# Longer first attention chain, windowed tile-number loads, spread scatters, and ScalarE rescaling of old sums

**Profiler page.** How to read it: one execution, slowest core, us unless ns; L and a number is a source line. 1 busy time by engine, 2 the same in 40 slices (tenths; PEclk the granted TensorE clock), 3 DMA queues, 4 the chain that set the end, 5 groups by cost and what they waited for, 6 DMA issues and landing times. The chain is left out here.

```text
span 10902.9 us, 161302 instructions
## 1 busy us (share of the span) xinstructions
PE 8534.5 (78%) x40291; PEld 6049.2 (55%) x40292; DVE 5603.5 (51%) x13842; ACT 3920.0 (36%) x12016; POOL 3774.2 (35%) x3838
## 2 busy tenths in 40 slices
PE   4876777765665267779997979799979988995899
PEld 2333444434554156348995658555655555663798
DVE  4426666656777521221115651477757676777111
ACT  0125555531111012111114543355545555553233
POOL 3663333304666154000004520255535545552000
PEclk9986776787777588768885559777667667776899
DMA  1053333341111242002211120133323333332000
GB/s 31 12 202 108 94 96 93 97 176 17 0 0 0 92 155 74 0 3 54 54 42 12 12 21 0 51 79 78 78 69 79 77 63 87 83 84 33 31 0 12
DMA packets 468487, 640.84 MB, mean 59 GB/s; under 512 B 250403, under 2 KB 369574, under 8 KB 455080
## 3 DMA queue, kind: packets, MB, share of 16 engines
q0 software_dynamic: 207360, 355.64, 15.3%
q1 hardware_dynamic: 260776, 281.81, 7.9%
HBM read 519.87 MB, written 117.31 MB: 58 GB/s over the span
## 5 line engine op out<-in xcount | busy, mean ns | idle before, releaser
L1434 POOL DMA_INDIRECT l3g_e_rows<-l3g_rows,l3g_e_records x1536 | 1490.5, 970 | 1236.0 <-PE l3g_e_sums L1505 795.5
L1505 PE MATMUL l3g_e_sums<-l3g_e_rows,l3g_e_one_hot 128*128 128x260 f32 x3072 | 1304.2, 599 | 23.4 <-DVE xn_all L1615 18.6
L1505 PEld LDWEIGHTS l3g_e_sums<-l3g_e_rows,l3g_e_one_hot 128*128 128x128 f32 x3072 | 877.4, 298 | 277.6 <-issue 66.3
L1575 DVE TENSOR_REDUCE l3g_e_block_max<-l3g_e_masked 128x2 f32<-128x1024 f32 x768 | 902.6, 1217 | 46.9 <-PE l3g_e_masked L1494 46.5
L2775 POOL DMA_INDIRECT l0g_edges_rows<-hgt_rows,l0g_edges_records x512 | 483.9, 945 | 902.2 <-PE l0g_edges_sums L2830 773.7
L457 POOL DMA_INDIRECT edge_counts<-l0f_experts_total,l0f_experts_idx x416 | 642.1, 1543 | 402.8 <-issue 243.7
L1543 ACT ACTIVATE l3g_e_rows<-l3g_e_rows 128x64 f32<-128x64 f32 x3072 | 775.1, 335 | 12.5
L1453 PEld LDWEIGHTS l3g_e_spread<-l3g_dst_max,l3g_e_one_hot_turned 128*128 128x128 f32 x3072 | 442.6, 222 | 314.9 <-issue 314.9
L1453 PE MATMUL l3g_e_spread<-l3g_dst_max,l3g_e_one_hot_turned 128*128 x3072 | 476.8, 282 | 117.4 <-DVEq L1599 95.0
L2911 ACT ACTIVATE l0g_edges_rows<-l0g_edges_rows 128x64 f32<-128x64 f32 x2048 | 500.6, 332 | 0.0
L1494 PE MATMUL l3g_e_masked<-l3g_e_codes_turned,row_codes 32*128 32x512 bf16 x1536 | 457.3, 419 | 31.3 <-DVE l3g_e_block_max L1575 30.7
(11 more groups left out here) (739 smaller groups left out, 18036.8 us busy)
## 6 DMA issues: line engine op xcount, KB each, us to landing
hgt_rows<-l0g_r_rows SPq DMA_DIRECT2D x25, 2064.0 KB
edge_counts<-l0g_ap_zeros SPq DMA_DIRECT2D x25, 1600.0 KB
l1g_deg_cnt<-edge_counts SPq DMA_DIRECT2D x25, 1600.0 KB
l1g_cnt<-edge_counts SPq DMA_DIRECT2D x25, 1600.0 KB
l2g_cnt<-edge_counts SPq DMA_DIRECT2D x25, 1600.0 KB
l3g_e_rows<-l3g_rows,l3g_e_records POOLq DMA_INDIRECT x1536
l3g_rows<-xn_all SPq DMA_DIRECT2D x15, 650.0 KB, 3.4
l3g_e_records<-edge_records SPq DMA_DIRECT2D x384, 24.0 KB, 1.9
```

The source lines that it names most:

```text
L1434: nc.gpsimd.indirect_dma_start(out=Gt[:, k, a, 0:ROW_W], out_offset=None, in_=S.table[:, :], in_offset=bass.IndirectOffsetOnAxis(ap=recs[: ...
L1505: ins = nc.tensor.matmul(po[:, 0:HF1], hot[:, k % ROWS4, a], Gt[:, k, a, 0:HF1], start=(a == 0), stop=(a == CHUNKS - 1))
L1575: nc.vector.tensor_reduce(tm[:, k % 2, 2 * half:2 * half + 2], pu[:, 2 * half:2 * half + 2, :], AX_X, ALU.max).then_inc(max_read, 1)
```

**Timings so far.**

| what | value |
|---|---|
| median of 3 runs | 10,899.7 us |
| the profiled execution, its own time | 10,904.91 us |
| its span in the profile | 10,902.9 us |
| PE busy | 8,534.5 us (78%) |
| VectorE (DVE) busy | 5,603.5 us (51%) |
| ScalarE (ACT) busy | 3,920.0 us (36%) |
| GpSimd (POOL) busy | 3,774.2 us (35%) |
| mean granted TensorE clock | 0.758 of full |

**Reference program.**

```python
# HGT (L0), per edge
score = sum(q_att[etype, col] * k[row], -1) * pri[etype] / sqrt(64)
ex = exp(score - segment_max(score, col)[col])
agg = segment_sum(ex / segment_sum(ex, col)[col] * v_msg[etype, row], col)
# GAT (L2's router and the three layers of L3), per edge
e = leaky_relu(al_s[src] + al_d[dst], 0.2)
ee = exp(e - segment_max(e, dst)[dst])
out = segment_sum(ee / (segment_sum(ee, dst)[dst] + 1e-16) * h[src], dst)
```

**Change tried.** Tile numbers are read for a window of blocks at once, without run-time bounds checks, and kept in registers. In the GAT loop ScalarE multiplies the old sums, and VectorE's `merge` only adds. In the HGT loop buffers are deeper and several steps of the chain run one block earlier. The scatters of edge records are distributed over more stages of L0.

```diff
+class Window:
+    def load(self):
+        if self.t is None:
+            self.t = self.nc.values_load_multi_w_load_instructions(
+                self.S.tile_of[0:1, ds(self.first, self.n)], engines=[self.eng.engine], min_val=0, max_val=T - 1,
+                skip_runtime_bounds_check_because="the sort writes only tile numbers from 0 to T - 1 there")[1]
+    def of(self, j):
+        def tile(o):
+            self.load()
+            return self.t[j - self.base + o]
+        return tile
+def each_block(nc, eng, S, before, ahead, one, ch=None, per=0):
...
+    with eng.Fori(0, GB - 2) as g:
...
+        w = Window(nc, eng, S, g * RING + (RING - 1), RING + 1 + far, RING - 1)
+        for k in range(RING):
+            one(g * RING + (RING + k), k, g + 1, RING, w.of(RING + k))
...
 # gat_edges, ScalarE
+                def rescale(i, k, t):
+                    a = S.acc[:, ds(t, 1)].rearrange("p a h f -> p (a h) f")
+                    act.wait_ge(corrected, i + 1)
+                    act.wait_ge(merged, i + 1)
+                    for h in range(HEADS):
+                        ins = nc.scalar.activation(a[:, h], a[:, h], ACT.Copy, scale=corr[:, k % ROWS4, h:h + 1])
+                    ins.then_inc(rescaled, 1)
...
+                    if live(at, -1):
+                        rescale(i - 1, (k - 1) % RING, tile(-1))
 # gat_edges, VectorE
-                def merge(i, k):
-                    t = tile(i)
+                def merge(i, k, t):
                     a = S.acc[:, ds(t, 1)].rearrange("p a h f -> p (a h) f")
-                    dve.wait_ge(corrected, i + 1)
-                    dve.wait_ge(merged, i + 1)
-                    ch.link(nc.vector.tensor_tensor(a, a, corr[:, k % ROWS4].unsqueeze(2).to_broadcast([P, HEADS, F + 1]),
-                                                    ALU.mult))
+                    dve.wait_ge(rescaled, i + 1)
                     dve.wait_ge(summed, i + 1 + RING)
...
 # hgt_edges, TensorE (one_hot, one_hot_turned, max_change, correction: 4 -> 8 slots; scores: 2 -> 4)
-                    if live(at, 1):
-                        spread_query(i + 1, (k + 1) % RING)
-                    if live(at, 2):
-                        make_hot(i + 2, (k + 2) % RING, at + 2 < 2)
-                    if live(at, 0):
-                        spread_maxima(i, k)
-                    if live(at, -1):
-                        add_up(i - 1, (k - 1) % RING, 0)
-                    if live(at, 1):
-                        turn_scores(i + 1, (k + 1) % RING, not live(at, 2))
-                    if live(at, -1):
-                        add_up(i - 1, (k - 1) % RING, 1)
                     if live(at, 1):
                         mask(i + 1, (k + 1) % RING, 0)
+                    if live(at, 2):
+                        spread_query(i + 2, (k + 2) % RING, tile(2))
+                    if live(at, 0):
+                        spread_maxima(i, k, tile(0))
                     if live(at, 3):
-                        turn_codes(i + 3, (k + 3) % RING, at + 3 < 1)
+                        make_hot(i + 3, (k + 3) % RING, at + 3 < 2)
+                    if live(at, -1):
+                        add_up(i - 1, (k - 1) % RING)
                     if live(at, 1):
                         mask(i + 1, (k + 1) % RING, 1)
+                    if live(at, 2):
+                        turn_scores(i + 2, (k + 2) % RING, not live(at, 3))
+                    if live(at, 4):
+                        turn_codes(i + 4, (k + 4) % RING, at + 4 < 1)
 # hgt_edges, VectorE: the new order of one step
-                        multiply(i + 1, (k + 1) % RING, uses(q, k, 1))
+                        take_max(i + 1, (k + 1) % RING, 0)
+                        t = tile(1)
                     if live(at, 0):
                         score(i, k)
+                    if live(at, 2):
+                        multiply(i + 2, (k + 2) % RING, uses(q, k, 2))
+                        add_and_split(i + 2, (k + 2) % RING)
+                    if live(at, -1):
+                        merge(i - 1, (k - 1) % RING, tile(-1))
                     if live(at, 1):
...
+                        take_max(i + 1, (k + 1) % RING, 1)
+                        raise_max(i + 1, (k + 1) % RING, t)
 # scatters, in l0_gnn and relation_rows
-            layernorm_T(nc, R, "l0g_ln", R.x, side=side, columns=32)
+            layernorm_T(nc, R, "l0g_ln", R.x, side=side, columns=33)
...
-                              A["L0_gnn_relation_pri"], v_t, S.table, side, -(-(side.EC - side.next) // T))
+                              A["L0_gnn_relation_pri"], v_t, S.table, side, side.EC - side.next)
-                    last = side.columns(columns, landed)
+                    last = side.columns(columns * (it + 1) // T - columns * it // T, landed)
```

More of the change, by code:

```diff
@@ L1326, in _, with __init__ @@
                 ch.link(nc.vector.memset(S.acc[:, :, :, F], 1.0))
+class Window:
+    def __init__(self, nc, eng, S, first, n, base=0):
+        self.nc, self.eng, self.S, self.first, self.n, self.base, self.t = nc, eng, S, first, n, base, None
+    def load(self):
[9 more added lines that the diff above has]
+def each_block(nc, eng, S, before, ahead, one, ch=None, per=0):
+    SC = S.SC
+    GB = SC // RING
+    far = ahead or 0
+    w = Window(nc, eng, S, 0, RING + far)
+    for i in range(-before, RING):
+        one(i, i % RING, i // RING, i, w.of(i))
+    with eng.Fori(0, GB - 2) as g:
+        if ch is not None:
+            ch.loop(g, RING * per)
+        w = Window(nc, eng, S, g * RING + (RING - 1), RING + 1 + far, RING - 1)
+        for k in range(RING):
+            one(g * RING + (RING + k), k, g + 1, RING, w.of(RING + k))
+    if ch is not None:
+        ch.end(GB - 2)
+    w = Window(nc, eng, S, SC - RING - 1, RING + 1, SC - RING - 1)
+    for i in range(SC - RING, SC + 1):
+        one(i, i % RING, i // RING, i, w.of(i))
 def gat_edges(nc, R, name, S, F):
@@ L1381, in gat_edges @@
         merged = st.sem("sums_merged")
+        rescaled = st.sem("sums_rescaled")
         pool_admitted = st.sem("pool_admitted")
@@ L1387, in gat_edges @@
         words = recs[:].bitcast(BF16)
[L1389 to L1401, removed]
         def live(at, off):
@@ L1444, in _, with spread_maxima @@
                 pe.sem_inc(summed, RING)
-                def spread_maxima(i, k):
-                    t = pe.value_load(S.tile_of[0:1, ds(i, 1)], min_val=0, max_val=T - 1)
+                def spread_maxima(i, k, t):
                     pe.wait_ge(hotT_kept, i + 1)
@@ L1507, in add_up, with one @@
                     ins.then_inc(summed, 1)
-                def one(i, k, q, at):
+                def one(i, k, q, at, tile):
                     if live(at, 0):
-                        spread_maxima(i, k)
+                        spread_maxima(i, k, tile(0))
                     if live(at, 3):
@@ L1520, in one @@
                         mask(i + 2, (k + 2) % RING)
-                block_steps(pe, one)
+                each_block(nc, pe, S, 4, 0, one)
             @block.scalar
             def _(act):
-                def one(i, k, q, at):
+                def rescale(i, k, t):
[5 more added lines that the diff above has]
+                    ins.then_inc(rescaled, 1)
+                def one(i, k, q, at, tile):
                     if live(at, 3):
@@ L1553, in one @@
                                              ).then_inc(corrected, 1)
-                block_steps(act, one)
+                    if live(at, -1):
+                        rescale(i - 1, (k - 1) % RING, tile(-1))
+                each_block(nc, act, S, 4, 0, one)
             @block.vector
@@ L1561, in _ @@
                 dve.sem_inc(max_read, 2)
-                def tile(i):
-                    return dve.value_load(S.tile_of[0:1, ds(i, 1)], min_val=0, max_val=T - 1)
                 def add_codes(i, k, n):
@@ L1584, in score, with raise_max @@
                     nc.vector.tensor_tensor(e, spread_d[:, :, HEADS:2 * HEADS], e, ALU.add).then_inc(scored, 1)
-                def raise_max(i, k):
-                    t = tile(i)
+                def raise_max(i, k, t):
                     top = S.top[:, ds(t, 1), :].rearrange("p a c -> p (a c)")
@@ L1629, in one @@
                     if live(at, -1):
-                        merge(i - 1, (k - 1) % RING)
-                block_steps(dve, one, ch, 2 + 5 + 1)
+                        merge(i - 1, (k - 1) % RING, tile(-1))
+                each_block(nc, dve, S, 4, 1, one, ch, 2 + 5)
                 dve.wait_ge(merged, SC + 1)
@@ L2349, in l1_ffn, with node_types @@
         slice_spread(nc, R, "l1f_out", A, S)
-def node_types(nc, R, name, node_type, skip, S):
+def node_types(nc, R, name, node_type, skip, S, side, columns):
     with Stage(nc, name) as st:
@@ L2359, in node_types @@
         sig_ready = st.sem("sigmoid_ready")
+        landed = st.sem("records_landed")
         chain_s = st.sem("dve_chain")
@@ L2364, in _ @@
                 nc.gpsimd.memset(nt[:], 0).then_inc(zeroed, 1)
```

(139 more changed lines are left out.)

8 lines of the change are left out of this document (2 added, 6 removed).

**Estimate beforehand.** The prediction took a ring of waits through ScalarE to bound the GAT step and PE to become HGT's limit; +200 + 25 - 160 - 10 made about +50 us, hence 10,950 us, range 10,700 to 11,180 us.

**After the run.** About level: a run takes 0.4% more time than it did.

The changed kernel takes 10,937.26 us (median of 6 runs, 10,926.75 to 10,948.94) against 10,896.59 us (median of 6 runs) before: a ratio of 1.004, 95% interval 1.0027 to 1.0053, so about 41 us slower. It was forecast at 10,950 us.

What follows compares the result with a forecast made beforehand.

Steps and rivals of the forecast that it cites:

- ring: GAT loop: waits from VectorE's merge and scores through ScalarE's weights, scales, correction and rescale to the next merge; 7.4 us.
- +200: Third GNN, 381 GAT steps: a step of 7.7 to 7.8 us, 0.5 us longer, loses about 200 us.
- The ring would last 7.4 us without loads: GAT step: 6.26 us without the rescale, 1.01 for four more activations, about 0.1 for handoffs.
- Window loads inside the ring: GAT loop: reading a window of tile numbers in one go on both engines adds an estimated 0.3 us a block.
- The router's 88 blocks may lose 25 us: Second network's loop: its 88 blocks may lose about 25 us.
- HGT gains 160 us: HGT loop: PE works while VectorE splits scores and becomes the limit; half its 2.7 us idle a step goes, about -160 us.
- A busier PE may be granted a lower clock: HGT loop: a clock below 0.72 is partly why only half of PE's idle time was expected to go.
- The scatters give 10 us: Spread scatters: some 10 us gained, being mostly hidden behind the table's stores.
- The strongest way to the other side: GAT: removed loads offset the ring; HGT nears 8.5 us of PE work; about 10,640 us. Chance of faster overall: 0.38.

**Why the prediction was right, and where its parts were not.**

The main cause of the measured outcome is a ring, a closed loop of waits, in the three GAT layers. ScalarE rescales the old sums at the end of its step, after the weights and scales that need VectorE's scores, and VectorE may not merge, and so not score the next block, until the rescale is done. The layers rise from 2,711.8 to 2,932.0 us, which uses up 173 us gained in the HGT loop and 29 us gained ahead of it. With the same rescale moved ahead of the weights in ScalarE's step the kernel took 10,396.48 us in place of 10,937.26: the place of the rescale alone costs 541 us.

The forecast was the sum of four parts, +200, +25, -160 and -10 us. The ring was foreseen and came out; the total of 10,950 us is nearer than the parts deserve, since the router's part was too high and the GAT, HGT and scatter parts were 20, 13 and 19 us off, and the reason given for HGT was mostly wrong.

- *The ring would last 7.4 us without loads.* Right: the usual step of the changed kernel is 7.44 or 7.45 us long. The sum of durations along the ring gave the new step directly, so it did not matter how long the old step was or what had bound it. The old one was taken as 7.2 us, a mean of the first layer; its usual step was 6.8 us, and 13 steps of 10 to 11 us raised the mean.
- *Window loads inside the ring, estimated at 0.3 us a block.* Too high, and the estimate came from no row: one step in eight, where the windows are read and a pass of the loop begins, is commonly 8.77 us, 1.33 more, or at most 0.17 a block. Some other steps of 8.2 to 8.4 us, in which ScalarE waits for TensorE's turned one-hot, add 0.14 a block in the first layer, and these the forecast did not have. So it is partly luck that the mean of the first layer, 979.7 / 127 = 7.71 us, meets the 7.7 to 7.8 forecast. The layers lost 220 us against 200 forecast.
- *The router's 88 blocks may lose 25 us.* Wrong in size: its loop took 596.6 us before and 595.1 after. PE is busy 592 of 595 us there at a granted clock of 0.50, the lower of its two levels, so its own work sets the step and the ring does not show. With the rescale moved, or the multiplication back on VectorE, the loop took 595.5 and 595.7 us.
- *HGT gains 160 us because the longer chain lets PE work while VectorE splits scores.* The size was right (173 us), the reason mostly not. With the new order kept and the tile numbers loaded singly and checked again, the loop took 1,361 us: the order is worth 57 us and the cheaper loads 115. The step that failed is that the loads were not priced in HGT at all. PE's idle time fell from 2.7 to 2.0 us a step (1,246 less 998 us over 127 steps), not by half; the rest of the gain is that PE's busy time, taken as fixed at 8.5 us a step, fell to 7.9 for the same work (1,074 to 998 us). VectorE still stands idle there for 61 us in 14 waits, one in each pass of eight blocks, for which the profile names no engine; 74 packets of instructions move in the loop, 76 before the change.
- *A busier PE may be granted a lower clock.* Not seen: the granted clock in HGT was 0.72 before, with PE busy 76% of the loop, and 0.73 after, with 80%.
- *The scatters give 10 us.* The HGT loop began 28.9 us earlier. By the traces the scatters, which GpSimd issues, had held up the stage that stores the table, rather than hiding behind its stores; no run put them back alone. The tile view of that stage, before and after (first and last store):

```profile
L2563 SPq DMA_DIRECT2D hgt_rows<-l0g_r_rows x25: 332/332/373, 593.3 to 812.3; - x25
```

```profile
L2596 SPq DMA_DIRECT2D hgt_rows<-l0g_r_rows x25: 332/332/372, 602.7 to 781.1; - x25
```

  The 25 stores are spread over 178 us instead of 219, and start 9 us later. Between the first and the last, TensorE waited 36.5 us for the rows that GpSimd prepares beside its scatters, and 1.5 us after the change:

```profile
PE l0g_r_pt L2587 <- POOL l0g_r_xs L2539: 36.5, 17, 7.0
```

```profile
PE l0g_r_pt L2620 <- POOL l0g_r_xs L2572: 1.5, 1, 1.5
```

- *The strongest way to the other side: removed loads shorten the GAT step as much as the ring lengthens it.* The loads were worth a great deal, but the ring more. With the multiplication on VectorE, windowed loads instead of single ones took the kernel from 10,650.02 to 10,426.51 us (-224); putting the rescale at the end of ScalarE's step then took it to 10,937.26 (+511). The forecast did not see that the change holds so large a gain, because it priced only the final step. The 10,640 us named for this rival do not follow from its condition: an HGT loop down to 8.5 us a step saves 2.7 us over 127 steps, 343 us, which with the scatters' 10 gives about 10,550.

How the loads cost so much can be read in the kernel before: ahead of the first instruction of `raise_max` VectorE is idle for about 0.75 us in every step, and the row names no engine as the one waited for. In the third layer, with the GAT loop as before in the changed kernel, that is 93 of 864 us. Only about half of the gap was gained: with windows on VectorE and TensorE, the second and third layers became 45 and 46 us shorter, because VectorE then waits for TensorE. The first layer became 92 us shorter. In it, with single loads, 13 steps had taken about 10 us while 72 packets of 8 KB moved on the queue that carries instructions; with windows no layer had more than 9 such packets.

The Trainium skill, page Perfetto Trace Analysis, section Optimizing Scalar/DVE Operations, says that some work may be moved from a saturated VectorE to ScalarE. Here VectorE, with the multiplication on it, was busy 653 of 817 us in the third layer. The same four activations cost 479 us in the three layers at the end of ScalarE's step and gave 58 us ahead of the weights (2,932.0 and 2,395.5 us against 2,453.5 with VectorE multiplying; the medians of the whole kernel give 511 and 30). So the trace agrees only where the moved work sits off the ring.

What stays open: with single loads, long steps with instruction packets came in the first two layers of the kernel before (914.5 and 931.0 us, the third 866.3) but, with the same GAT code in the changed kernel, only in the first (909.8, then 862.2 and 864.2); which layers they strike, and whether the packets cause them, was not tried. Nor was it tried whether the cost of a single load lies in the load or in its bounds check.

**What to carry to other kernels.**

When an operation moves to another engine, write down the loop of waits that goes through its new place in that engine's program order, and add the durations along it: that sum is a floor for the step, whatever the engines' busy shares are. Work that depends only on the previous step belongs ahead of work that depends on this one; here moving two lines changed the time by 541 us. Look also for short gaps with no releaser that recur in every step of an in-order engine: scalar loads are not counted as busy, and reading them in windows in the GAT and router loops took 224 us off the kernel here. Compare like loops with each other too: three layers of the same code took 914.5, 931.0 and 866.3 us, and the mean of one of them was not its usual step.

**What the runs showed of the hardware that was not expected.**

A tile number loaded on VectorE left a gap of 0.75 us at one place of every GAT step; the step's other load, which follows an instruction of 0.69 us, left no such gap (2.0 us over 9 waits in a layer). A window of ten of them, read without checks, shows as about 0.2 us once in eight steps (2.8 us over 14 waits), and ScalarE's window of nine commonly as 0.63 us.

In three of the six GAT layers with single loads one step in eight was 3 us or more longer than its neighbours, and only in these did packets of the instruction queue move all through the layer (72 against at most 9). The router's loop points the same way: 596.6 and 595.1 us with 8 packets each in the kernels before and after, and 608.9 us with 48 when its single loads were put back.

The granted clock did not fall where PE was busier. In the third GAT layer it was 0.68 with PE busy 877 of 976 us (the ring), and 0.75 with PE busy 792 of 809 us (the rescale ahead of the weights), as the last row of this windows view of that run shows:

```profile
8632.00:9441.00 809.00, 791.90 (x3632) 515.02 (x3632) 605.57 (x1626) 623.92 (x2140) 466.85 (x485) 0.75 0.39 86
```

In the router's loop, by contrast, PE is busy nearly all the time, 592 of 595 us, at 0.50, the lower of the clock's two levels (1.2 of 2.4 GHz).
